# A recurrent-attention and expert kernel: TensorE's loop written out, two small products turned round, a bias folded into its weights

## The chip, the cores and the metric

The kernel runs on one core of one Trainium2 chip. The metric is the device time of one execution, in microseconds (us). Three runs of the kernel before took 659.94, 659.37 and 651.79 us: a median of 659.37. A fourth execution was profiled; it took 653.42 us, and its span from the first to the last instruction is 651.6 us.

The engines are named as in the profile: PE (TensorE, matmuls; PEld is its weight load), DVE (VectorE), ACT (ScalarE), POOL (GpSimd), SP (SyncE, which here issues every DMA).

## The reference

x holds 32 sequences of 256 tokens with 128 channels, in fp32. Two layers are computed. In both, `xn = layernorm(x)`, and the layer ends as `x = x + s * silu(f)`.

```python
# layer 0, s: a gated recurrence, 2 heads of 64 (here rewritten as products over levels of blocks)
w = sigmoid(xn0 @ Wx @ Ww + bw); k = xn0 @ Wk; v = xn0 @ Wv; r = sigmoid(xn0 @ Wr)
state = (1 - w_t) * state + k_t v_t^T ;  out_t = r_t . state ;  s = out @ Wo
# layer 0, f: 8 experts, the best 2 of each token
probs = sigmoid(xn @ router_w.T); top_w, sel = top_k(probs, 2); top_w /= sum(top_w)
f = sum_e cw[t, e] * (relu(xn @ w1_e)**2 @ w2_e)
# layer 1, s: linear attention, 16 heads of 8
q = relu(xn @ Wq.T + bq); k = relu(xn @ Wk.T + bk); v = xn @ Wv.T + bv
out = (q . sum_n k v^T) / max(q . sum_n k, 1e-6);  s = layernorm(out + xn) * gamma + beta
# layer 1, f: xn mixed with the token before it (zero before the first)
xr = mu_r*xn + (1-mu_r)*xn_prev;  xk = mu_k*xn + (1-mu_k)*xn_prev
f = sigmoid(xr @ Wr.T) * (relu(xk @ Wk.T)**2 @ Wv.T)
```

## The kernel before

The 8192 tokens are worked through in 8 turns of 1024. A turn has two lanes, g = 0 and 1, each with 512 tokens (4 tiles of 128, two sequences). All tiles of a lane have their own buffers; eight PSUM banks are used, four for each lane (`c0`, `c1`, `h`, `y`). Which product fills a bank, and in which order, stands in one table (`FILLS`); a product waits until the one before it in its bank is drained. Every wait is a semaphore count, and each engine's order of work is written by hand.

A turn has three stages, and the stages of two turns are interleaved:

- **front** (of turn i+1): layer norm, transposes of xn and zn, the products for routing (L397, one 8-column result per token tile), decay, k, r (L381), values (L388), the diagonal of the recurrence (`diag`, L406, one 2-column result per tile) and level 0 of it (L428). On DVE: `front_route` (top 2, their share), `front_root`, `front_stats` (statistics for turn i+2), `front_diag`.
- **main** (of turn i): eight steps, each with one level of the recurrence (L428, L436, L441) and one expert in both lanes (L450 to L452 in, L459 out). DVE scales each expert's hidden values (L891), ACT squares them (L646), DVE and POOL grow r and k by a level (L882, L1209). Then the mix of the recurrence (L478).
- **tail** (of turn i): layer 1. xn1 is transposed (L376), ACT copies it to SBUF (L747) and scales it twice (L750, L751), PE makes q (L563) and k, v (L570 and L571), ffn_k (L381), ffn_r (L388), the sums over k and v (L489), ffn_v and the context (L498).

On PE a turn is: main(i), front_products(i+1) beginning with route, tail_turned(i), front_values(i+1), tail_start(i), diag(i+1), tail_ffn(i), tail_sums(i), front_level(i+1), tail_end(i). PE, ACT, DVE, POOL and SP each run their own instruction stream. Turn 0 and turn 7 are written out in all five; PE's turns 1 to 6 are one loop body (L619).

The k, v product adds its bias with an extra matmul: a ones matrix times `bkv_two`, the bias split into a high and a low fp32r part, accumulated ahead of the real product (L570). It is done 8 times in a turn. `bkv_two` and `ones` are made once, by five DVE operations at the start (L1110 to L1118).

Routing and diagonal load each tile of the tokens as weights (128 columns) and stream the small matrix past it (8 or 2 columns), so their results have tokens on partitions, which is the form that DVE wants next. ACT drains routing into `probs` (L685); DVE takes the diagonal straight from PSUM (L961).

In the tail, DVE's order is: x1 (L1001 to L1012), its moments, xn1 (L854), front_route (from L901), the shift (L1025, L1026), front_root, statistics and diag of lane 0, then of lane 1, then the masks on the k, v sums (L1033, L1035), grow r, f2, context.

Of the kernel before, what the change touches and what calls it, by code (L numbers as in the profile page):

```python
# [29 lines left out]
ALU = mybir.AluOpType  # L30
ACT = mybir.ActivationFunctionType
F32 = mybir.dt.float32
# [12 lines left out]
LEVELS = 7  # L45
BLK = 32
# [17 lines left out]
EARLY = {"WxT": P, "Ww": P, "WvT0": P, "Wo": P, "ident": P, "Wk0": P, "Wr0": P, "routerT": E,  # L64
         "head_cols": NH, "ln_g": 1, "ln_b": 1, "bw": 1, "bq": 1, "mu_r": 1, "mu_k": 1}
# [30 lines left out]
def build(nc, x, w, out):  # L96
# [3 lines left out]
    with ExitStack() as ctx:  # L100
# [26 lines left out]
        ones = sb("ones", [P, P], F32R)  # L127
        bkv_hi = sb("bkv_hi", [P, 2 * P], F32R)
        bkv_lo = sb("bkv_lo", [P, 2 * P], F32R)
        bkv_two = sb("bkv_two", [P, 2 * P], F32R)  # L130
# [39 lines left out]
        probs = lanes("probs", [P, TILES, 16])  # L170
        top = lanes("top", [P, TILES, E])
# [52 lines left out]
        bkv_split = sem("bkv_split")  # L224
# [16 lines left out]
                 "xn1T", "xn1", "xr", "zn"]  # L241
# [120 lines left out]
        def _(pe):  # L362
# [28 lines left out]

            def route(i, g):

                drained(pe, i, g, "xnT")
                writable(pe, i, g, "route")
                for j in range(TILES):
                    last = mm(at("route", g)[:, j * E:(j + 1) * E], xnT[g][:, j * P:(j + 1) * P], WT["routerT"][:],  # L397
                              start=True, stop=True)
                fills(last, g, "route")

            def diag(i, g):

                ready(pe, i, g, "rk")
                writable(pe, i, g, "diag")
                for j in range(TILES):
                    last = mm(at("diag", g)[:, j * NH:(j + 1) * NH], rk[g][:, j * P:(j + 1) * P],  # L406
                              WT["head_cols"][:], start=True, stop=True)
                fills(last, g, "diag")
# [150 lines left out]
            def tail_start(i):  # L559
                for g in both:  # L560
                    ready(pe, i, g, "xn1T")
                    writable(pe, i, g, "q")
                    fills(mm(at("q", g)[:], WT["WqT"][:], xn1T[g][:, :, 1:], start=True, stop=True), g, "q")  # L563
                for g in both:
                    for name, tiles in (("kv_lo", (0, 1)), ("kv_hi", (2, 3))):
                        writable(pe, i, g, name)
                        for m, j in enumerate(tiles):
                            c = 1 + (j % CH) * P
                            o = at(name, g)[:, m * 256:(m + 1) * 256]
                            mm(o, ones[:], bkv_two[:], start=True, stop=False)  # L570
                            last = mm(o, xn1T[g][:, j // CH, c:c + P], WT["WkvT"][:], start=False, stop=True)  # L571
# [30 lines left out]
            pe.wait_ge(bkv_split, 5)  # L602
# [16 lines left out]
            with pe.Fori(1, TURNS - 1) as i:  # L619
                turn(i)  # L620
# [750 lines left out]
```

## Time and profile before

| | us | share of the span |
|---|---|---|
| profiled execution | 653.42 | |
| its span | 651.6 | |
| PE busy (PEld busy) | 583.3 (497.2) | 90% (76%) |
| DVE busy | 494.8 | 76% |
| ACT busy | 396.7 | 61% |
| POOL busy | 350.7 | 54% |
| granted TensorE clock, mean | 0.956 of full speed | |
| instruction packets, queue q8 | 46, 0.75 MB | |

Busy shares are means over stages with different limits. In the timeline, a group's start is that of its first instruction; matmuls overlap, so the cost of a group is best taken from its start to the start of the next one. An fp32 matmul appears as two records, an fp32r one as a single record. What a wait is put down to is inferred; "issue" means that the profile shows nothing for which the engine waited.

### The profile page before, as it was taken

What the parts mean: (1) busy time and instruction counts of PE and PEld (TensorE: products, weight loads), DVE (VectorE), ACT (ScalarE), POOL (GpSimd) and SP (SyncE); (2) the same over time, 40 slices, a digit from 0 to 9 for tenths busy, and PEclk for the clock granted to TensorE, in tenths of its full rate; (3) what the DMA queues carried; (4) which work ended last, traced back from release to release, by engine and by line L of the source; (5) the groups of instructions that cost most, each with busy time, mean ns of one, the idle gap of its engine ahead of it and who ended that gap; (6) DMA issues with size and microseconds to landing.
All of it is one profiled execution on the core that took longest, in us unless ns stands there. A gap on an engine that the chain in (4) does not pass through costs nothing. (4 is left out here: it accounts for less than half of the span.)

```text
span 651.6 us, 17683 instructions
## 1 busy us (share of the span) xinstructions
PE 583.3 (90%) x6246; PEld 497.2 (76%) x6246; DVE 494.8 (76%) x1526; ACT 396.7 (61%) x830; POOL 350.7 (54%) x383
## 2 busy tenths in 40 slices
PE   4789999999999996999989999799977999999680
PEld 4479977897888975898878978589765897789570
DVE  5886597979798794778889797587964879597645
ACT  4646484686757683666837966367753677537251
POOL 5784058544695257652595456552664526574205
PEclk9889999999999998999999999799996999999795
DMA  7072015403341204403043024221152311460101
GB/s 238 4 216 80 4 32 153 110 3 97 98 117 46 76 22 132 113 20 98 21 143 97 16 80 133 59 75 39 59 134 66 69 33 33 133 131 2 33 1 33
DMA packets 47485, 49.59 MB, mean 76 GB/s; under 512 B 5952, under 2 KB 30528, under 8 KB 47296
## 3 DMA queue, kind: packets, MB, share of 16 engines
q1 hardware_dynamic: 47424, 48.72, 26.5%
q8 instruction: 46, 0.75, 0.5%
q14 instruction: 15, 0.12, 0.1%
HBM read 44.24 MB, written 4.46 MB: 75 GB/s over the span
## 5 line engine op out<-in xcount | busy, mean ns | idle before, releaser
L646 ACT ACTIVATE act_sq<-u 128x512 f32<-128x512 f32 x128 | 76.6, 625 | 127.4 <-DVE u L891 100.2
L1209 POOL TENSOR_TENSOR kF<-kF,tot 128x256 f32<-128x256 f32 x96 | 93.2, 990 | 86.5 <-PE bank_c L428 54.2
L459 PEld LDWEIGHTS bank_y<-late,act_sq 128*128 128x128 f32 x1024 | 124.3, 192 | 5.4
L459 PE MATMUL bank_y<-late,act_sq 128*128 128x128 f32 x1024 | 124.7, 275 | 0.0
L891 DVE SCALAR_TENSOR_TENSOR u<-bank_h,cw_b 128x512 f32<-128x512 f32 x128 | 83.7, 683 | 37.7 <-PE bank_h L452 37.3
L882 DVE TENSOR_TENSOR rF<-rF,tot 128x512 f32<-128x512 f32 x96 | 86.4, 934 | 17.5 <-PE bank_c L436 11.7
L450 PE MATMUL bank_h<-xnT_hi,w_hi 128*128 128x512 f32 x128 | 60.9, 476 | 3.3 <-DVE att L1055 2.4
L1180 POOL TENSOR_TENSOR rs<-ve,minus_half 128x4 f32<-128x4 f32 x32 | 32.5, 1017 | 54.4 <-DVE ve L850 54.3
L428 PE MATMUL bank_c<-rF,kF 128*32 128x32 f32 x2560 | 33.7, 204 | 29.5 <-issue 25.5
L428 PEld LDWEIGHTS bank_c<-rF,kF 128*32 128x32 f32 x2560 | 28.3, 115 | 35.6 <-issue 31.2
L1281 POOL TENSOR_TENSOR o_out<-att,x 128x512 f32<-128x512 f32 x16 | 20.8, 1298 | 64.2 <-DVE att L1077 64.2
L451 PE MATMUL bank_h<-xnT_hi,w_lo 128*128 128x512 f32 x128 | 52.7, 412 | 0.0
L452 PE MATMUL bank_h<-xnT_lo,w_hi 128*128 128x512 f32 x128 | 52.6, 411 | 0.0
L1238 POOL TENSOR_TENSOR xnT_lo<-u,xnT_hi 128x512 fp32r<-128x512 f32 x16 | 20.4, 1296 | 45.1 <-ACT xnT_hi L697 45.1
L450 PEld LDWEIGHTS bank_h<-xnT_hi,w_hi 128*128 128x128 f32 x128 | 25.3, 198 | 16.1 <-issue 5.5
L478 PE MATMUL bank_h<-vw,a_diag 128*128 128x128 f32 x256 | 33.8, 275 | 0.0
L714 ACT ACTIVATE att<-ysum,bias_y,rs 128x128 f32<-128x128 f32 x64 | 26.2, 482 | 11.9 <-DVE bias_y L1067 11.9
L1272 POOL TENSOR_TENSOR ysum<-att,xn 128x512 f32<-128x512 f32 x16 | 21.5, 1365 | 19.6 <-DVE att L1055 19.6
L478 PEld LDWEIGHTS bank_h<-vw,a_diag 128*128 128x128 f32 x256 | 31.2, 192 | 0.0
L1033 DVE TENSOR_TENSOR kvm<-bank_y,late 128x256 f32<-128x256 f32 x16 | 6.8, 425 | 32.0 <-PE bank_y L489 32.0
L452 PEld LDWEIGHTS bank_h<-xnT_lo,w_hi 128*128 128x128 f32 x128 | 25.5, 199 | 6.2
L381 PE MATMUL bank_c<-act_sq,early 128*128 128x512 f32 x64 | 30.1, 592 | 0.0
(158 smaller groups left out, 1462.5 us busy)
## 6 DMA issues: line engine op xcount, KB each, us to landing
cw_b<-cw_rows SPq DMA_DIRECT2D x128, 256.0 KB, 4.3
x_in<-x SPq DMA_DIRECT2D x16, 256.0 KB, 3.1
x_res<-x SPq DMA_DIRECT2D x16, 256.0 KB, 2.9
out<-o_out SPq DMA_DIRECT2D x16, 256.0 KB, 2.2
late<-in_late SPq DMA_DIRECT2D x1, 1024.0 KB, 7.9
cw_rows<-rootT SPq DMA_DIRECT2D x64, 4.0 KB, 1.4
vw<-in_w SPq DMA_DIRECT2D x1, 512.0 KB, 6.4
early<-in_early SPq DMA_DIRECT2D x1, 456.0 KB, 5.5
```

The source lines that it names most:

```text
L381: fills(mm(at(name, g)[:], weight, moving, start=True, stop=True), g, name)
L428: last = mm(ps[b:b + BLK, j * BLK:(j + 1) * BLK], kF[g][:, tokens], q, start=True, stop=True)
L450: mm(o, w1_hi[:, cols], xnT_hi[g][:], start=True, stop=False)
L451: mm(o, w1_lo[:, cols], xnT_hi[g][:], start=False, stop=False)
L452: fills(mm(o, w1_hi[:, cols], xnT_lo[g][:], start=False, stop=True), g, name)
L459: last = mm(at("moe", g)[:, j * P:(j + 1) * P], act_sq[g][:, j * P:(j + 1) * P], w2[:, e, :], start=(e == 0 and j == 0), stop=(e == E - 1) ...
L478: last = mm(o, s, v, start=(n == 0), stop=(n == len(parts) - 1))
L646: af(act_sq[g][:], u[g][:], ACT.Square).then_inc(done["act_sq"][g], 1)
L882: tt(right, right, left_tot, ALU.mult).then_inc(done["rF_level"][g], 1)
L891: drains(stt(u[g][:], at(f"h{e}", g)[:], 0.0, cw_b[n][g][:], ALU.max, ALU.mult), g, f"h{e}")
L1180: tt(rs[g][:], ve[g][:], minus_half[:, 0, :], ALU.pow).then_inc(done[name][g], 1)
L1209: tt(left, left, pairs(g, l)[:, :, 1:2].to_broadcast([P, G // (2 * half), half]), ALU.mult).then_inc(done["kF_level"][g], 1)
```

## The change

It has four parts. (1) PE's six inner turns are written out as straight code in place of the loop; the other engines keep theirs. (2) Routing and diagonal load the small matrix, padded to 32 columns, as weights, and stream the tokens; four matmuls of 128 columns each write one 32-partition quarter of PSUM. Their results have tokens along the free dimension, so DVE transposes them back in 32x32 blocks. (3) The bias of k and v goes into the weights: the rows of xn1 have zero mean, so the weights are freed of their column mean, xn1T is stored plus 1, and the weights get bias/128 added; q gets its weight without mean for the same reason. The shifted copies xk and xr subtract what the 1 adds. (4) At the start five bias operations of DVE give way to other ones, and PE makes the means.

```diff
+Q = 32
-EARLY = {"WxT": P, "Ww": P, "WvT0": P, "Wo": P, "ident": P, "Wk0": P, "Wr0": P, "routerT": E,
-         "head_cols": NH, "ln_g": 1, "ln_b": 1, "bw": 1, "bq": 1, "mu_r": 1, "mu_k": 1}
+EARLY = {"WxT": P, "Ww": P, "WvT0": P, "Wo": P, "ident": P, "Wk0": P, "Wr0": P, "routerT": Q,
+         "head_cols": Q, "ln_g": 1, "ln_b": 1, "bw": 1, "bq": 1, "mu_r": 1, "mu_k": 1}
@@ PE
+            def quarter_products(name, g, weight, tokT):
+                tokens = tokT[:].rearrange("p (j q t) -> p q j t", j=TILES, q=P // Q) 
+                for q in range(P // Q):
+                    last = mm(at(name, g)[q * Q:(q + 1) * Q, 0:P], weight, tokens[:, q], start=True, stop=True)
+                fills(last, g, name)
 def route(i, g):
-                for j in range(TILES):
-                    last = mm(at("route", g)[:, j * E:(j + 1) * E], xnT[g][:, j * P:(j + 1) * P], WT["routerT"][:],
-                              start=True, stop=True)
+                quarter_products("route", g, WT["routerT"][:], xnT[g])
 def diag(i, g):
-                for j in range(TILES):
-                    last = mm(at("diag", g)[:, j * NH:(j + 1) * NH], rk[g][:, j * P:(j + 1) * P],
-                              WT["head_cols"][:], start=True, stop=True)
+                quarter_products("diag", g, WT["head_cols"][:], rk[g])
@@ tail_start
-                    fills(mm(at("q", g)[:], WT["WqT"][:], xn1T[g][:, :, 1:], start=True, stop=True), g, "q")
+                    fills(mm(at("q", g)[:], w_q[:], xn1T[g][:, :, 1:], start=True, stop=True), g, "q")
...
-                            mm(o, ones[:], bkv_two[:], start=True, stop=False)
-                            last = mm(o, xn1T[g][:, j // CH, c:c + P], WT["WkvT"][:], start=False, stop=True)
+                            last = mm(at(name, g)[:, m * 256:(m + 1) * 256], xn1T[g][:, j // CH, c:c + P], w_kv[:],
+                                      start=True, stop=True)
@@ PE, before turn 0
-            pe.wait_ge(bkv_split, 5)
+            pe.wait_ge(loaded, 32)
+            pe.wait_ge(mean_set, 1)
+            writable(pe, 0, 0, "moe")
+            mm(bank["y"][0][:, 0:P], mean_of[:], WT["WqT"][:], start=True, stop=True)
+            mm(bank["y"][0][:, P:3 * P], mean_of[:], WT["WkvT"][:], start=True, stop=True).then_inc(mean_mm, 1)
+            pe.wait_ge(qkv_set, 3)
...
-            with pe.Fori(1, TURNS - 1) as i:
+            for i in range(1, TURNS - 1):
                 turn(i)
@@ ACT
-                    drains(af(probs[g][:, :, 0:E], at("route", g)[:, 0:TILES * E].rearrange(
-                        "p (j e) -> p j e", e=E), ACT.Sigmoid), g, "route")
+                    drains(af(probsT[g][:], at("route", g)[:, 0:P], ACT.Sigmoid), g, "route")
...
-                    af(xn1T[g][:, :, 1:], now, ACT.Copy).then_inc(done["xn1T"][g], 1)
+                    af(xn1T[g][:, :, 1:], now, ACT.Identity, bias=1.0).then_inc(done["xn1T"][g], 1)
...
-                    af(xk[g][:], now, ACT.Copy, scale=WT["mu_k"][:])
-                    drains(af(xr[g][:], now, ACT.Copy, scale=WT["mu_r"][:]), g, "xn1T")
+                    af(xk[g][:], now, ACT.Identity, bias=less_k[:], scale=WT["mu_k"][:])
+                    drains(af(xr[g][:], now, ACT.Identity, bias=less_r[:], scale=WT["mu_r"][:]), g, "xn1T")
@@ DVE, front_route
                 for g in both:
                     drained(dve, i, g, "route")
-                    stand_alone(dve)
+                    last = nc.vector.transpose(probs_q[g][:].rearrange("p j q -> p (j q)"), probsT[g][:])
+                front_step(i, last)
+                stand_alone(dve)
+                for g in both:
+                    nc.vector.tensor_copy(probs[g][:, :, 0:E], probs_q[g][:, :, 0:E])
                     for j in range(TILES):
-                        last = nc.vector.max(top[g][:, j, :], probs[g][:, j, 0:E])
+                        last = nc.vector.max(top[g][:, j, :], probs_q[g][:, j, 0:E])
@@ DVE, front_diag
                 full(dve, i, g, "diag")
+                nc.vector.transpose(diag_q[g][:].rearrange("p j q -> p (j q)"), at("diag", g)[:, 0:P]
+                                    ).then_inc(done["diag_q"][g], 1)
+                ready(dve, i, g, "diag_q")
...
-                ins = nc.vector.copy_predicated(a_blk[g][:].rearrange("p j h t -> p (j h) t"), m, d)
+                ins = nc.vector.copy_predicated(a_blk[g][:], m, d)
@@ DVE, start of the program
+            ts(less_k[:], WT["mu_k"][:], 1.0, 1.0, ALU.mult, ALU.subtract)
+            ts(less_r[:], WT["mu_r"][:], 1.0, 1.0, ALU.mult, ALU.subtract)
...
-            nc.vector.tensor_copy(bkv_hi[:], ROW["bkv"][:]).then_inc(bkv_split, 1)
...
-            stt(bkv_two[:], bkv_hi[:].bitcast(F32), WT["ident"][:, 0:1], bkv_lo[:].bitcast(F32),
-                ALU.mult, ALU.add).then_inc(bkv_split, 1)
-            nc.vector.tensor_scalar(ones[:], WT["ident"][:], 0.0, 1.0, ALU.mult, ALU.add).then_inc(bkv_split, 1)
             front_root(0)
             for g in both:
                 front_diag(0, g)
             start_grow(0)
             for g in both:
                 front_stats(1, g)
+            dve.wait_ge(mean_mm, 1)
+            tt(w_q[:], WT["WqT"][:], bank["y"][0][:, 0:P], ALU.subtract).then_inc(qkv_set, 1)
+            tt(w_kv[:], WT["WkvT"][:], bank["y"][0][:, P:3 * P], ALU.subtract).then_inc(qkv_set, 1)
+            dve.wait_ge(qkv_set, 2)
+            stt(w_kv[:], ROW["bkv"][:], 1.0 / P, w_kv[:], ALU.mult, ALU.add).then_inc(qkv_set, 1)
```

The early load grows by 54 columns of 128 fp32 (27 KB on 456 KB), and `xn1T` starts as ones in place of zeros.

## Rows read from the trace of the kernel before

**Rows 1.** The page, part 1: busy us, share of the span, instructions.
```profile
PE 583.3 (90%) x6246; PEld 497.2 (76%) x6246; DVE 494.8 (76%) x1526; ACT 396.7 (61%) x830; POOL 350.7 (54%) x383
```
**Rows 2.** Timeline of PE, route of turns 1, 2, 3, 7: start us, us, instruction.
```profile
77.97 1.85 PE L397 MATMUL bank_c<-early,u 128*128 128x8 f32 x16
151.64 1.85 PE L397 MATMUL bank_c<-early,u 128*128 128x8 f32 x16
223.92 1.85 PE L397 MATMUL bank_c<-early,u 128*128 128x8 f32 x16
...
537.21 1.85 PE L397 MATMUL bank_c<-early,u 128*128 128x8 f32 x16
```
**Rows 3.** Waits of PE, 90 to 600 us: us in total, times, longest.
```profile
PE bank_c L428 <- issue: 20.0, 6, 5.8
```
**Rows 4.** Windows: busy us of PE, PEld, DVE, ACT, POOL, then clock, DMA.
```profile
258.00:261.00 3.00, 0.50 (x37) 0.40 (x32) 0.00 (x0) 0.00 (x0) 0.73 (x1) 0.50 0.02 5
```
**Rows 5.** DMA queues, 34 to 108, 182 to 254, 254 to 333 us: packets, MB, share.
```profile
q8 instruction: 6, 0.10, 0.5%
...
q8 instruction: 2, 0.03, 0.3%
...
q8 instruction: 7, 0.11, 0.6%
```
**Rows 6.** Timeline of PE, second turn, from front_products to tail_end.
```profile
153.35 1.10 PE L381 MATMUL bank_c<-act_sq,w_decay 128*128 128x512 f32 x2
...
158.58 1.04 PE L376 MATMUL bank_y<-early,xn 128*128 128x128 f32 x8
159.45 3.62 PE L388 MATMUL bank_c<-w_vo,act_sq 128*128 128x256 f32 x16
162.91 1.88 PE L563 MATMUL bank_h<-xn1T,late 128*128 128x512 f32 x4
...
169.04 1.84 PE L406 MATMUL bank_c<-early,rk 128*128 128x2 f32 x16
...
175.70 1.16 PE L489 MATMUL bank_y<-v_tok,k_tok 128*128 128x129 f32 x8 [0.31 <-ACT sig L639]
176.79 0.77 PE L428 MATMUL bank_c<-rF,kF 128*32 128x32 f32 x64
177.48 2.05 PE L388 MATMUL bank_h<-late,act_sq 128*128 128x128 f32 x16
```
**Rows 7.** Timeline of DVE, the same turn: idle before it in brackets.
```profile
147.95 1.28 DVE L1001 TENSOR_TENSOR sig<-bank_y,sig 128x512 f32<-128x512 f32 x2
...
157.51 0.64 DVE L901 MAX8 top<-probs 128x8 f32<-128x8 f32 x8
...
172.65 0.45 DVE L961 COPY_PREDICATED a_blk<-late,bank_c 128x256 f32<-128x256 uint32 x1
175.42 0.42 DVE L1033 TENSOR_TENSOR kvm<-bank_y,late 128x256 f32<-128x256 f32 x1 [2.33 <-PE bank_y L489]
...
176.90 0.42 DVE L1033 TENSOR_TENSOR kvm<-bank_y,late 128x256 f32<-128x256 f32 x1 [0.95 <-PE bank_y L489]
```
**Rows 8.** Groups by line and shape, ACT: busy us, mean ns, idle before.
```profile
L639 ACT ACTIVATE act_sq<-bank_c,early 128x512 f32<-128x512 f32 x16 | 12.5, 782 | 0.3 <-PE bank_c L376 0.3
...
L750 ACT ACTIVATE xk<-bank_y,early 128x512 f32<-128x512 f32 x16 | 11.3, 707 | 0.0
```
**Rows 9.** Timelines of DVE, POOL and PE at the start of turn 0.
```profile
36.83 0.17 DVE L948 TENSOR_SCALAR ve_x<-inv_x 128x4 f32<-128x4 f32 x1
...
34.03 1.64 POOL L1209 TENSOR_TENSOR kF<-kF,decay 128x256 f32<-128x256 f32 x2
...
35.07 1.30 PE L428 MATMUL bank_c<-rF,kF 128*32 128x32 f32 x64 [5.06 <-issue]
```
**Rows 10.** One line's, one tile's instructions, DVE: ns min/median/max, first and last start.
```profile
L936 DVE STREAM_TRANSPOSE rootT<-root x16: 168/191/213, 26.7 to 553.3; 128x32 f32<-128x32 f32 x16
...
L917 DVE TENSOR_TENSOR gap<-probs,rest x16: 178/723/1304, 19.6 to 547.9; 128x32 f32<-128x32 f32 x16
```

More of the change, by code:

```diff
@@ L126, in build @@
         w2 = WT["w2"].rearrange("p (e n) -> p e n", e=E)
[L127 to L130, printed above, removed]
+        mean_of = sb("mean_of", [P, P])
+        w_q = sb("w_q", [P, P])
+        w_kv = sb("w_kv", [P, 2 * P])
+        less_r, less_k = sb("less_r", [P, 1]), sb("less_k", [P, 1])
         w1_hi = sb("w1_hi", [P, E * W], F32R)
@@ L170, in build @@
         probs = lanes("probs", [P, TILES, 16])
+        probsT = lanes("probsT", [P, P])
+        probs_q = lanes("probs_q", [P, TILES, Q])
+        diag_q = lanes("diag_q", [P, TILES, Q])
         top = lanes("top", [P, TILES, E])
@@ L223, in build @@
         prep_done = sem("prep_done")
-        bkv_split = sem("bkv_split")
+        mean_set = sem("mean_set")
+        mean_mm = sem("mean_mm")
+        qkv_set = sem("qkv_set")
         w1_loaded = sem("w1_loaded")
@@ L240, in build @@
                  "rstd1", "rstd2", "s2", "sig0", "sig1", "tot_level", "x1", "xk", "xn", "xnT_hi", "xnT_lo",
-                 "xn1T", "xn1", "xr", "zn"]
+                 "xn1T", "diag_q", "xn1", "xr", "zn"]
         done = {n: sems(n + "_done") for n in names}
@@ L395, in route @@
                 writable(pe, i, g, "route")
-                for j in range(TILES):
-                    last = mm(at("route", g)[:, j * E:(j + 1) * E], xnT[g][:, j * P:(j + 1) * P], WT["routerT"][:],
-                              start=True, stop=True)
-                fills(last, g, "route")
+                quarter_products("route", g, WT["routerT"][:], xnT[g])
             def diag(i, g):
@@ L957, in front_diag @@
                 full(dve, i, g, "diag")
-                d = at("diag", g)[:, 0:TILES * NH].unsqueeze(2).to_broadcast([P, TILES * NH, BLK])
-                m = WT["diag_mask"][:].bitcast(U32).unsqueeze(1).to_broadcast([P, TILES * NH, BLK])
+                nc.vector.transpose(diag_q[g][:].rearrange("p j q -> p (j q)"), at("diag", g)[:, 0:P]
+                                    ).then_inc(done["diag_q"][g], 1)
+                ready(dve, i, g, "diag_q")
+                d = diag_q[g][:, :, 0:NH].unsqueeze(3).to_broadcast([P, TILES, NH, BLK])
+                m = WT["diag_mask"][:].bitcast(U32).unsqueeze(1).unsqueeze(1).to_broadcast([P, TILES, NH, BLK])
                 stand_alone(dve)
-                ins = nc.vector.copy_predicated(a_blk[g][:].rearrange("p j h t -> p (j h) t"), m, d)
+                ins = nc.vector.copy_predicated(a_blk[g][:], m, d)
                 drains(ins, g, "diag")
```

16 lines of the change are left out of this document (5 added, 11 removed).

## The prediction

> **What bounds the kernel now.** I read the page first: PE is busy for 90% of the span [rows 1]. Then PE's timeline, to see how a turn is made up. From one route to the next a turn takes 73.67 us, and the next one 72.28 [rows 2]; in them PE has hardly a gap. But the six turns from 77.97 to 537.21 take 459.24 us, 76.5 each [rows 2], so some are longer. The list of waits says where: six gaps, 20.0 us together, the longest 5.8, all in front of the level product L428, put down to "issue", that is to nothing seen [rows 3]. In one of them all engines stand still but for one short operation of POOL, and the granted clock is at 0.50, the lower of its two levels, 1.2 GHz [rows 4]. PE alone is late there, with no data missing. The DMA view cut by turn fits a late instruction stream: PE's queue brings 6 packets of code in turn 0, 2 in a turn after which the loop's jump back is followed by a gap, and 7 in the turn that begins with this gap [rows 5]. The six gaps stand in pairs at three of the loop's five jumps back; turn 0, the passage into the loop and the passage out of it have none though their code has to be fetched too.
>
> The third view is DVE's timeline in the tail, since PE's own gaps there are small. From 147.95 to 173.0 DVE has no idle time to speak of, and PE's transposes of xn1 at 158.58 [rows 6] start only 1.1 us after DVE's xn1 is ready (its next operation begins at 157.51 [rows 7]). After the diagonal of lane 1 (172.65) DVE waits 2.33 and 0.95 us for PE's k, v sums [rows 7]. And the second of these sums waited 0.31 us for ACT [rows 6]. So in the tail PE, ACT and DVE lie within 1 to 3 us of one another, and what PE saves there is not what the turn saves.
>
> **The change, part by part.** The sum is made against the profiled execution: 653.4 us, span 651.6. The median of the runs, 659.37, is 6.0 above it, and one run 1.6 below; my reading is that runs differ in how many jumps stall (20.0/3 = 6.7 us for one).
>
> *The loop.* An unstalled turn taken at 73.67 gives 442.0 for six, so 17.2 us of the 459.24 are stall; at 72.28 it is 25.6 [rows 2]. I take the 20.0 that the gaps sum to [rows 3], between the two. The slow clock after a gap is in the turn lengths. Straight code needs its 6 or 7 packets in every turn [rows 5], up to 0.11 MB, and turn 0 had no gap with them: price 0. If that cover fails it is the third rival. Term: -20.0, bounds -17 to -26.
>
> *Route and diag on PE.* Now route takes from 151.64 to 153.35, 1.71 us a turn, for eight matmuls [rows 2, 6], and diag as much. The new form is four matmuls of 128 fp32 columns for each lane. A streamed column costs 159.45 to 162.91 = 3.46 us over 8x256 columns, 1.69 ns [rows 6], so 0.216 us for a matmul on its own. From above: the four run one after the other, 0.87 a lane, 1.73 a turn, no gain. From below: all four at once, 0.22 a lane. The nearest row is level 0, which also writes 32-partition quarters from 32-column weights: 32 matmuls of 32 columns in 0.69 us (176.79 to 177.48), 22 ns each where 54 would be due [rows 6]. Quarters do overlap, 2.5 times at these short ones, and longer ones hide more of each start. I take 0.3 a lane: each product falls from 1.71 to 0.6 a turn, 1.1 saved twice. The Trainium skill, "TensorEngine Tiling (Array Packing)", Key Properties, speaks against it: changing the tiling mode drains the engine, and the change adds four such switches a turn. No row isolates that; level 0 carries its own switches inside its 0.69 us.
>
> *The bias matmul.* 64 fp32r matmuls go. Their busy time misleads, since it overlaps. From q to diag it is 169.04 - 162.91 = 6.13 us [rows 6]; q needs 1024 columns, 1.73, and k, v 8x256, 3.46. That leaves 0.94 us a turn saved.
>
> PE is thus relieved by 1.1 + 1.1 + 0.9 = 3.1 us a turn.
>
> *DVE.* New in front_route: two 128x128 transposes, a wait for them, two small copies. The transpose of 128x32 takes 0.19 us [rows 10]; its 96 further columns at 1.35 ns (the 128x512 pair of L1001 takes 1.28 us [rows 7], 1.25 ns a column, and a little more) add 0.12. With overlap of starts I take 0.22 each, 0.1 each copy, 0.1 for the wait: 0.75. In front_diag two transposes out of PSUM and two waits on themselves: 0.65. Together 1.4 us a turn; from below 0.8 (all starts hidden), from above 3.9, if both copies and the wait fall behind an operation of POOL: the subtraction L917 shows what that costs, 178 ns at its shortest, 1304 at its longest [rows 10]. The transpose L936 never shows it (213 at most), so I take the low side. The Trainium skill, "SBUF — State Buffer", Who interferes with whom, says that a copy between SBUF tiles can take the port pair that DVE shares with GpSimd and is then blocked for a whole instruction; it would put the two copies at up to 2.3 us more a turn, and the turn's gain at nothing. No row of this kernel shows such a copy under a busy POOL.
>
> *ACT.* A bias and a scale together cost 782 ns, a scale alone 707 [rows 8]: four activations 0.075 slower, and two (L747) by a like amount: 0.5 us a turn.
>
> *What a turn gains.* Route shorter by 1.1: PE reaches the xn1 transposes at 157.5, which is when xn1 is ready, so all of it counts. DVE's chain now ends at 173.0 + 1.4 = 174.4, still 1.0 before the 175.42 at which it gets the first sums, and 2.5 before 176.90. The second sums wait for ACT. Ahead of them ACT is 1.0 earlier by the route, gets back some 1.4 of short waits for PE's k, v products, and pays 0.5: 1.9 earlier. DVE can take both sums off by about 175.4, against 177.4: 2.0 earlier, and everything up to the next main stage follows it. PE saved 3.1, so it now waits about 1.1 us for ACT and DVE. Seven turns of 2.0: -14. Bounds: 0 a turn (DVE at its upper bound) and 2.4 (ACT pays nothing): 0 to -17.
>
> *The start.* Before, turn 0's first product starts at 35.07, right behind POOL's first growth, which starts at 34.03 and takes 0.8 a lane [rows 9]. (The 5.06 put down to issue is this.) Afterwards PE also waits for `qkv_set`, and DVE does that work behind front_stats(1), whose last operation ends at 37.0 [rows 9]; two subtractions and one multiply-add of up to 256 columns, 0.42 each by L1033 [rows 7] with two waits, make 1.35. PE starts at 38.4: +3.3. Behind PE in that wait stands all of turn 0, so it is paid in full. Bounds +2 to +6: above, because DVE's start also has transposes. The five dropped operations lay ahead of a wait for POOL and give nothing. The larger early load: 27 KB more, at most 0.3, behind ACT's xn: 0.
>
> *The last tail.* PE alone sets it from xn1 to the context; the bias matmuls give 1.2 there (0.9, and a start). Term: -1.2.
>
> Sum: 653.4 - 20.0 - 14 + 3.3 - 1.2 = 621.5 us; I say 622. Against the median of 659.37 that is -5.7%.
>
> **The rivals.** (A) *The tail eats the gain.* DVE or ACT is the bound there, and the 3.1 us of PE turn into waits. For it: DVE without idle time from 147.95 to 173.0, two copies in the middle of POOL's work. Against: 3.28 us of waits behind it. Turn gain 0: 622 + 14 = 636. Chance 0.18, with half of it (629) in between.
> (B) *The gaps are not the jump's.* Then writing out takes nothing away: 622 + 20 = 642. Against it: no gap at any passage without a jump. Chance 0.05.
> (C) *Straight code starves PE, the other side.* At every passage from tail to main, where transfers of expert weights for tokens are densest, the next packet comes late, seven times rather than three. At 6.7 us each: 622 + 47 = 669, 1.4% slower than the median; at the longest, a gap of 5.8 with its partner of 2.5, 8.3: 622 + 58 = 680, 3.1% slower. It makes the kernel slower by 2% (above 672.6) from 7.2 us a passage on. Against it: turn 0 into turn 1 and turn 6 into turn 7 are straight code, and show none. Chance 0.03.
> (D) *Quarters don't overlap.* PE gains 0.9 a turn, some of which ACT's cost takes: 0.7 a turn, 622 + 9 = 631. Chance 0.07, against the 22 ns above.
> The Trainium skill, "Runtime: NRT & Kernel Launch", Instruction fetch mechanics, says that a taken branch forces a fetch of its target while sequential code is fetched ahead; by it (B) and (C) are out. The trace agrees in the gaps, though two of five jumps show none.
>
> **How the numbers follow.** The forecast, 616 to 628, has 0.60; below 616 (DVE slips past POOL, stalls worth 26) 0.07. The range must leave out no more than 0.2: from 614 to 637 it takes the forecast, (A) and (D) and leaves (B), (C) and what lies beneath. A measurement of this kernel can tell about 2% from no change, 646.2 to 672.6. Faster by more: the forecast, (A), (B), (D), 0.93. Within: part of (C) and of a mixture of (A), (B), 0.04. Slower: 0.03.
>
> **What would show it.** No gap put down to issue in front of L428 past turn 0, and six route-to-route turns within 1.5 us of each other at 71 to 72. Route and diag at about 0.6 a turn on PE. DVE's wait before L1033 shrunk to about 1. A wait of PE at L489 for ACT of about 1 us, where 0.31 stood. L428 of turn 0 at about 38.4. Runs that lie closer together than before. The prediction is wrong if gaps stay without a jump, if DVE has new waits on POOL in front_route, or if a turn stays above 73.

## The result and the profile after

The kernel after takes 629.5 us (629.26, 629.22, 630.66 and 629.73), against 659.08 for the kernel before on the same chip (four runs, 651.79 to 659.94): a ratio of 0.958, interval 0.951 to 0.965. Forecast were 622 us and a range of 614 to 637. The profiled execution took 629.26 us, its span 627.5, which is 24.1 less than before. The mean granted clock is 0.973, against 0.956. Beside the experiments the kernel before fell into a slower state of the chip in three of eight executions (e1 to e4), one of seven (e5 to e8) and four of seven (e9 to e12), and each ratio is to the others, so that those of e9 to e12 rest on three.

Part 1 of the page of the kernel after (busy us, share, instructions), to be read beside [rows 1]:

```profile
PE 561.7 (90%) x6186; PEld 464.8 (74%) x6186; DVE 515.3 (82%) x1575; ACT 398.1 (63%) x830; POOL 360.7 (57%) x383
```

PE lost 21.6 us of busy time and DVE gained 20.5. That DVE line already says more than the forecast did: it had DVE at 1.4 us a turn, some 11 in all.

**Where the 24.1 us came from.** A turn is best measured from one decay product (the first instruction of L381, now L387, right behind route) to the next. It starts at 79.67 and 538.91 before, six turns in 459.24; after, at 83.07 and 515.95, six turns in 432.88. So the start lost 3.4, the six turns gained 26.4, and the end from there gained 1.1 (112.69 to 111.55). One by one the turns after take 71.34, 73.71, 71.36, 73.67, 71.41 and 71.39; before, 73.68, 72.27, 79.15, 73.66, 78.70 and 81.78.

Timeline of PE in the first of these six turns (start us, us, instruction, idle before), answering to [rows 6], which are from the second:

```profile
82.16 0.65 PE L402 MATMUL bank_c<-u,early 128*32 128x128 f32 x16
83.07 1.10 PE L387 MATMUL bank_c<-act_sq,w_decay 128*128 128x512 f32 x2 [0.27 <-ACT probsT L696]
...
92.63 1.88 PE L570 MATMUL bank_h<-xn1T,w_q 128*128 128x512 f32 x4
...
97.89 0.64 PE L402 MATMUL bank_c<-rk,early 128*32 128x128 f32 x16
98.47 1.12 PE L387 MATMUL bank_y<-xk,late 128*128 128x512 f32 x2
...
102.83 1.16 PE L496 MATMUL bank_y<-v_tok,k_tok 128*128 128x129 f32 x8 [0.59 <-ACT sig L650]
104.46 1.16 PE L496 MATMUL bank_y<-v_tok,k_tok 128*128 128x129 f32 x8 [0.47 <-ACT sig L650]
```

PE's own savings are there: route 0.64 where 1.71 stood, diag 0.58 (97.89 to 98.47), and from q to diag 5.26 where 6.13 stood. What is new are waits for ACT: 0.27 behind route, 0.59 and 0.47 before the two k, v sums, where 0.31 stood once. The list of PE's waits from 80 to 590 us (us in total, times, longest) answers to [rows 3]; the row of 20.0 us has become one of 1.3:

```profile
PE bank_y L496 <- ACT sig L650: 7.5, 14, 0.6
PE bank_h L505 <- DVE f L1060: 5.3, 7, 1.8
...
PE bank_c L435 <- issue: 1.3, 2, 0.7
```

Timeline of DVE in the same turn, answering to [rows 7]; the first seven rows are front_route's and front_diag's new work, then come the two masks on the k, v sums and a growth of r that matters later:

```profile
87.78 0.50 DVE L910 STREAM_TRANSPOSE probs_q<-probsT 128x128 f32<-128x128 f32 x2
88.42 1.21 DVE L914 COPY probs<-probs_q 128x32 f32<-128x32 f32 x1
...
89.82 1.03 DVE L914 COPY probs<-probs_q 128x32 f32<-128x32 f32 x1
...
101.67 0.31 DVE L973 STREAM_TRANSPOSE diag_q<-bank_c 128x128 f32<-128x128 f32 x1
102.13 1.30 DVE L979 COPY_PREDICATED a_blk<-late,diag_q 128x256 f32<-128x256 uint32 x1
...
105.43 0.31 DVE L973 STREAM_TRANSPOSE diag_q<-bank_c 128x128 f32<-128x128 f32 x1
105.89 0.45 DVE L979 COPY_PREDICATED a_blk<-late,diag_q 128x256 f32<-128x256 uint32 x1
106.23 0.42 DVE L1051 TENSOR_TENSOR kvm<-bank_y,late 128x256 f32<-128x256 f32 x1
...
106.66 0.41 DVE L1051 TENSOR_TENSOR kvm<-bank_y,late 128x256 f32<-128x256 f32 x1
...
115.23 2.64 DVE L893 TENSOR_TENSOR rF<-rF,tot 128x512 f32<-128x512 f32 x2
```

The timeline of POOL in the same turn shows what lies beside the three long ones:

```profile
88.32 2.50 POOL L1245 TENSOR_TENSOR rk<-r_sig,kF 128x512 f32<-128x512 f32 x2 [1.61 <-ACT r_sig L650]
90.77 2.50 POOL L1250 TENSOR_TENSOR rd<-r_sig,decay 128x512 f32<-128x512 f32 x2
...
101.85 2.68 POOL L1255 TENSOR_TENSOR xnT_lo<-u,xnT_hi 128x512 fp32r<-128x512 f32 x2 [3.13 <-ACT xnT_hi L707]
```

A copy of 128x32 elements takes over 1 us when POOL is in one of its products, and front_route takes 8.0 us (87.78 to 95.81) instead of 6.5 (157.51 to 164.05 before). All instructions of a line over the whole execution (ns min/median/max, first and last start) tell the kinds apart:

```profile
L914 DVE COPY probs<-probs_q x16: 156/1030/1583, 16.2 to 522.7; 128x32 f32<-128x32 f32 x16
...
L979 DVE COPY_PREDICATED a_blk<-late,diag_q x16: 447/456/1297, 28.4 to 533.7; 128x256 f32<-128x256 uint32 x16
...
L910 DVE STREAM_TRANSPOSE probs_q<-probsT x16: 266/288/313, 15.6 to 521.3; 128x128 f32<-128x128 f32 x16
```

The transposes are never held; the copy nearly always is. DVE's `den` (L919), behind the copies, is held too: 0.90 and 1.23 us in this turn, where 0.17 and 0.16 stood before.

### The profile page after: what moved, and what is told of

The parts are those of the page before. It is cut to its first block and busy times, and to the rows that moved or that the text cites. A ratio compares the mean times of both kernels' runs of the same rounds, so it can differ in the third digit from the quotient of the medians.

```text
span 627.5 us, 17359 instructions
## 1 busy us (share of the span) xinstructions
PE 561.7 (90%) x6186; PEld 464.8 (74%) x6186; DVE 515.3 (82%) x1575; ACT 398.1 (63%) x830; POOL 360.7 (57%) x383
## 5 line engine op out<-in xcount | busy, mean ns | idle before, releaser
L1226 POOL TENSOR_TENSOR kF<-kF,tot 128x256 f32<-128x256 f32 x96 | 90.1, 958 | 63.6 <-PE bank_c L443 32.3
L893 DVE TENSOR_TENSOR rF<-rF,tot 128x512 f32<-128x512 f32 x96 | 87.8, 948 | 15.3 <-PE bank_c L443 11.7
L902 DVE SCALAR_TENSOR_TENSOR u<-bank_h,cw_b 128x512 f32<-128x512 f32 x128 | 83.5, 682 | 17.8 <-PE bank_h L459 17.3
L457 PE MATMUL bank_h<-xnT_hi,w_hi 128*128 128x512 f32 x128 | 59.0, 461 | 5.6 <-DVE att L1073 4.2
L458 PE MATMUL bank_h<-xnT_hi,w_lo 128*128 128x512 f32 x128 | 51.1, 399 | 0.0
L459 PE MATMUL bank_h<-xnT_lo,w_hi 128*128 128x512 f32 x128 | 51.1, 399 | 0.0
L1238 POOL TENSOR_TENSOR share<-share,plus_half 128x8 f32<-128x8 f32 x16 | 28.1, 1770 | 16.6 <-DVE share L929 16.6
L1289 POOL TENSOR_TENSOR ysum<-att,xn 128x512 f32<-128x512 f32 x16 | 25.1, 1588 | 19.2 <-DVE att L1073 19.2
L1255 POOL TENSOR_TENSOR xnT_lo<-u,xnT_hi 128x512 fp32r<-128x512 f32 x16 | 21.2, 1348 | 22.8 <-ACT xnT_hi L707 22.8
L387 PE MATMUL bank_c<-act_sq,early 128*128 128x512 f32 x64 | 30.1, 592 | 0.0
L785 ACT ACTIVATE sig<-f 128x512 f32<-128x512 f32 x16 | 9.9, 631 | 30.8 <-DVE f L1060 30.8
```

Of the source, the lines that this page charges most:

```text
L387: fills(mm(at(name, g)[:], weight, moving, start=True, stop=True), g, name)
L457: mm(o, w1_hi[:, cols], xnT_hi[g][:], start=True, stop=False)
L458: mm(o, w1_lo[:, cols], xnT_hi[g][:], start=False, stop=False)
L459: fills(mm(o, w1_hi[:, cols], xnT_lo[g][:], start=False, stop=True), g, name)
L893: tt(right, right, left_tot, ALU.mult).then_inc(done["rF_level"][g], 1)
L902: drains(stt(u[g][:], at(f"h{e}", g)[:], 0.0, cw_b[n][g][:], ALU.max, ALU.mult), g, f"h{e}")
```

## The experiments

Each was timed in three rounds beside the kernel before; a ratio is to that. The kernel after was not run again beside them, and chips differed, so a difference to its 629.5 is less firm than a ratio; the readings rest on the turn lengths of the profiled executions. Turns are counted from one decay product to the next.

**e1_loop_only**: the kernel before, with PE's loop alone written out.

```diff
-            with pe.Fori(1, TURNS - 1) as i:
+            for i in range(1, TURNS - 1):
```

> The kernel before with one edit: PE's inner six turns written out as straight code. Theory J (the gaps are the jump's): no gap put down to issue ahead of the level products of the six inner turns, turns of 72.3 to 73.7 us, and the profiled 653.4 less 20: 633.4 us, runs within 1.5 us of one another. The other three parts together are then worth about 4 us (629.5 measured with them). Rival S (shorter and different code is what takes the gaps away, not the missing jump): gaps stay, time 650 to 660.

636.06 us (ratio 0.970, interval 0.964 to 0.975). Its turns: 73.68, 73.66, 73.67, 73.68, 72.29, 73.66. Its waits of PE hold one row of "issue" from 80 to 590 us:

```profile
PE bank_c L428 <- issue: 6.0, 7, 0.9
```

None over 0.9 is left. The six turns fall from 459.24 to 440.64: the loop was worth 18.6 us in the turns (17.3 in the whole span, since the first decay product comes 1.3 later here) and 20.7 by the medians. Of the 26.4 us that the turns gained, the other three parts gave the remaining 7.8. The seven waits are of two kinds, which the section on the prediction tells apart: five of 0.84 to 0.94 are for DVE's growth, and two, of 0.59 and 0.77, are for code.

**e2_loop_kept**: the kernel after, with the loop back (the same edit, backwards).

> The changed kernel with PE's loop put back. Theory J: gaps at some of the five jumps back, 6.7 us for each, so 645 to 655 us, with runs several us apart. Rival S: no gaps, 629 to 631 us.

642.42 us (0.980, 0.974 to 0.986), under the 645 to 655 expected: the loop costs 12.9 here, 11.2 of it in the six turns. Turns: 71.27, 71.26, 79.87, 71.27, 79.15, 71.29. Two stall, not three, and by the same two gaps; PE's timeline:

```profile
259.33 0.73 PE L435 MATMUL bank_c<-rF,kF 128*32 128x32 f32 x35 [5.78 <-issue]
262.23 0.65 PE L435 MATMUL bank_c<-rF,kF 128*32 128x32 f32 x29 [2.17 <-issue]
```

The DMA view cut by turn (packets of PE's code, MB, share) for 108 to 182, 254 to 331 and 404 to 482 us:

```profile
q8 instruction: 7, 0.11, 0.6%
...
q8 instruction: 9, 0.15, 1.0%
...
q8 instruction: 9, 0.15, 0.9%
```

In the turns between them, 182 to 254 and 331 to 404, there is no packet at all. So one pass over the loop's body runs from code that is already there, and the next waits for its first packets. That is the pairing of [rows 5], and it upholds the fetch as the cause. It is no strict alternation: in the kernel before, the last two stalls, which end at 409.5 and 491.1, stand in passes that follow each other, each with 9 packets. The result lies lower than expected because one stall fewer and no turn of 73.7 occurred.

**e3_no_copy**: the kernel after without DVE's two copies; the operations that read `probs` read `probs_q`.

```diff
-                    nc.vector.tensor_copy(probs[g][:, :, 0:E], probs_q[g][:, :, 0:E])
-                        last = nc.vector.match_replace(rest[g][:, j, :], pick[g][:, j, :], probs[g][:, j, :], 0.0)
+                        last = nc.vector.match_replace(rest[g][:, j, :], pick[g][:, j, :], probs_q[g][:, j, 0:16], 0.0)
-                    last = tt(gap[g][:], probs[g][:, :, 0:E], rest[g][:, :, 0:E], ALU.subtract)
+                    last = tt(gap[g][:], probs_q[g][:, :, 0:E], rest[g][:, :, 0:E], ALU.subtract)
```

> The changed kernel without DVE's two copies into probs in front_route: the replacement and the subtraction read probs_q. Theory P (DVE is the tail's bound, and its new operations stand behind POOL's): the copies take 1.2 and 1.0 us where 0.1 of work is; without them front_route ends up to 2 us earlier, a turn falls by 1 to 1.5 us, the kernel to 619 to 623 us. Rival A (ACT is the bound, as its two waits by PE at the k, v sums of 0.59 and 0.47 us suggest): DVE only waits longer for the sums, the kernel stays within 1 us of 629.5.

625.63 us (0.954, 0.948 to 0.960), 3.9 less than after: the direction is right, the size below the 7 to 10 expected. The one quick turn is 70.60, 0.76 less than after's 71.36. But the other five are 72.0. In those DVE's growth of r for the second level meets POOL's `ysum` (in the last two of them PE has waited 1.43 and 0.98 us for code just before). First the timeline of DVE, then that of POOL:

```profile
113.90 3.81 DVE L893 TENSOR_TENSOR rF<-rF,tot 128x512 f32<-128x512 f32 x2
```

```profile
114.06 2.50 POOL L1288 TENSOR_TENSOR ysum<-att,xn 128x512 f32<-128x512 f32 x2
```

An earlier DVE moved into another operation of POOL.

**e4_early_set**: the kernel after; PE's mean products before front_values(0), DVE's three weight operations before front_root(0).

```diff
@@ DVE, start of the program
+            dve.wait_ge(mean_mm, 1)
+            tt(w_q[:], WT["WqT"][:], bank["y"][0][:, 0:P], ALU.subtract).then_inc(qkv_set, 1)
...
             front_root(0)
...
             for g in both:
                 front_stats(1, g)
-            dve.wait_ge(mean_mm, 1)
-            tt(w_q[:], WT["WqT"][:], bank["y"][0][:, 0:P], ALU.subtract).then_inc(qkv_set, 1)
...
```

> The changed kernel with the making of w_q and w_kv moved: PE's two products of means ahead of front_values(0), DVE's three operations ahead of front_root(0). Theory W (PE's first turn waits for DVE's weights behind front_stats): turn 0's level 1 starts at about 35.5 rather than 39.05, the kernel at 626 us. Rival: PE waits for POOL's growth of k anyway (it ends at 36.7), which leaves 2.5 us: 627 us. No effect on the turns in either.

621.94 us (0.948, 0.943 to 0.954), 7.5 less than after. Turn 0's first product starts at 36.17 where it was 39.05 after, and the first decay product at 81.12, 2.0 sooner. A further 4.7, which neither theory of the expectation had, come from the turns: all six take 71.35 to 71.40, and the two of 73.7 are gone. Nothing inside a turn was edited; only where DVE and POOL stand to each other when turn 1 begins.

**e5_old_route**: the kernel after with routing as before (128 token columns as weights, `af(probs[g][:, :, 0:E], ...)`, no transposes and no copies).

```diff
-                quarter_products("route", g, WT["routerT"][:], xnT[g])
+                for j in range(TILES):
+                    last = mm(at("route", g)[:, j * E:(j + 1) * E], xnT[g][:, j * P:(j + 1) * P],
+                              WT["routerT"][:, 0:E], start=True, stop=True)
```

> The changed kernel with routing as before (tokens loaded as weights, no transpose and no copy on DVE). Theory P (DVE, held up by POOL at the shared tiles, ends the tail): PE gives back 0.8 us a turn, which its waits before the k, v sums cover, DVE is 1.5 us shorter in front_route; a turn stays at 71 to 71.5 or falls, the kernel at 624 to 630 us. Rival A (PE and ACT set it): 0.8 us more in seven turns, 635 us.

634.08 us (0.967, 0.960 to 0.974), 4.6 more than after, where 624 to 630 was expected; the rival's 635 is nearer. Its turns are 73.04 four times, 74.88 and 73.42. Beside e3 it shows what the turned route is worth: in both, DVE reaches the context 27.1 behind the decay product and its growth takes 3.8 in the held turns, but e5's turns are 1.0 longer, 0.8 of it between route and the decay product (1.70 for 0.92). Against the quick turns of the kernel after comes DVE's growth, held in four turns, and a wait for code of 1.89 and 1.73 in the other two. The expectation had neither. PE's waits:

```profile
PE bank_c L438 <- issue: 8.8, 8, 1.9
```

**e6_old_diag**: the kernel after with the diagonal as before.

```diff
-                quarter_products("diag", g, WT["head_cols"][:], rk[g])
+                for j in range(TILES):
+                    last = mm(at("diag", g)[:, j * NH:(j + 1) * NH], rk[g][:, j * P:(j + 1) * P],
+                              WT["head_cols"][:, 0:NH], start=True, stop=True)
-                nc.vector.transpose(diag_q[g][:].rearrange("p j q -> p (j q)"), at("diag", g)[:, 0:P]
-                                    ).then_inc(done["diag_q"][g], 1)
-                ready(dve, i, g, "diag_q")
```

> The changed kernel with the diagonal as before. Theory P: DVE loses two transposes, two waits and the 0.85 us by which its masked copy, now with two inputs in SBUF, stood behind POOL: 1.7 us a turn; PE's 1.1 us more lie where it waits 0.59 and 0.47 us for ACT. A turn falls by about 1 us, the kernel to 620 to 624 us. Rival A: unchanged at 629 to 631 us or up to 5 us slower.

624.25 us (0.954, 0.947 to 0.961): 5.3 less than after. So in this kernel the turned diagonal costs, although it takes 1.1 us a turn off PE. DVE's masked copy is 0.45 in both lanes again, and the first mask on the sums starts at 105.38 instead of 106.23. Its turns: 70.63, 71.00, 72.26, 71.01, 71.92, 71.02. PE's waits show that what the turned form saved on PE had gone into waiting for ACT (7.5 us in 14 waits after):

```profile
PE bank_y L499 <- ACT sig L653: 2.2, 7, 0.3
```

**e7_old_bias**: the kernel after with the bias of k, v as before (ones matmul, `bkv_two`, its five DVE operations, ACT's copies without a bias).

```diff
-                            last = mm(at(name, g)[:, m * 256:(m + 1) * 256], xn1T[g][:, j // CH, c:c + P], w_kv[:],
-                                      start=True, stop=True)
+                            o = at(name, g)[:, m * 256:(m + 1) * 256]
+                            mm(o, ones[:], bkv_two[:], start=True, stop=False)
+                            last = mm(o, xn1T[g][:, j // CH, c:c + P], WT["WkvT"][:], start=False, stop=True)
```

> The changed kernel with the bias of k and v as before: ones times bkv_two, no weights made at the start, xk, xr, xn1T without a bias on ACT. Theory P: the eight matmuls (0.95 us a turn) end ahead of the same waits for ACT and DVE and cost little, ACT is 0.5 us a turn shorter, the start 2 to 3 us: 625 to 628 us. Rival A, PE's k, v products are on the path: 7 times 0.9 more and 1.2 in the last tail, less 2: 635 us.

628.07 us (0.959, 0.951 to 0.967), 1.4 less than after, which is within the spread of these runs. The first decay product is at 79.91, 3.2 sooner; a quick turn takes 71.78 instead of 71.36, but the six together, of which two are held here as well, only 0.3 more (433.20 against 432.88). What lies behind the last decay product takes 2.3 more (113.89 against 111.55). As placed, the part costs 3.2 at the start and gives nearly all of it back behind the turns, not in them.

**e8_both_mended**: e3 and e4 together.

> The changed kernel with both mends: no copies in front_route, and the weights made before front_root(0). If the two add up as turns and start: turns at 70.6 (DVE's growth of r ahead of POOL's sum) or 72.0 (behind it), as without the copies, the start 2 us earlier: 622 to 624 us. If the port between DVE and POOL falls out another way, all turns at 70.6: 617 us. The start alone gave 621.9.

621.15 us (0.948, 0.941 to 0.954), no better than e4 alone at 621.94. Turns: 72.02, 70.64, 70.63, 70.62, 72.92, 71.86. The quick turn is e3's, but half of the turns are held: the first at DVE's growth, the last two first by waits for code of 1.87 and 1.27 us.

**e9_late_sum**: the kernel after, with POOL's `ysum` put off by two steps of main.

```diff
-                        if last_out and n == 0:
+                        if last_out and n == 2:
```

> The changed kernel with one step of POOL moved: the sum of attention and xn1 (128x512, two tiles read) comes two levels later in main, at n = 2. In the traces so far DVE's growth of r for level 1 stands 1.3 to 2 us behind it (a pair takes 2.64 us in the quick turns, 3.33 in the slow, where 1.3 of work is). Theory Q (who gets to the shared tiles first there makes a turn quick or slow): with the sum gone the pair takes 1.3 to 1.5 us, all turns are quick, 71.4 us or up to 1 us less, the kernel at 618 to 625 us. Rival: the block comes back two levels later, against DVE's next growth, and PE waits there: 627 to 631 us.

626.24 us (0.961, 0.952 to 0.969), 3.3 less than after, and between the two theories (618 to 625, or 627 to 631). Turns: 71.02 to 71.07 five times, 72.68 once. DVE's growth at the same place, from the timeline of DVE, stood at 2.64 after and is now short:

```profile
115.54 1.55 DVE L893 TENSOR_TENSOR rF<-rF,tot 128x512 f32<-128x512 f32 x2
```

**e10_mended_diag**: e8 with the old diagonal.

> Both mends, and the diagonal as before. If the gains add as busy time of DVE does: 621.2 less 3 to 5, 616 to 618 us. If PE is the bound by now (it runs 1.1 us more of diag a turn, and the turns were at 70.6 at best): 620 to 623 us, nothing gained.

624.8 us (0.957, 0.952 to 0.962): missed. Gains that were seen singly did not add: four of its six turns are 72.0 to 72.1, two 70.6 to 70.7. Two of the four are held by the growth, and in the other two PE waits 1.97 and 1.00 us for code. The waits of PE have 6.6 us of "issue" in front of the level product where e6 had 2.3:

```profile
PE bank_c L438 <- issue: 6.6, 7, 2.0
```

**e11_mended_late**: e8 with the late `ysum` of e9.

> Both mends and the late sum. Theory Q: all turns at 70.6 or less, which takes the 1.4 us of each of the three slow turns and the level's own wait: 613 to 617 us. Rival as in the late sum alone: 620 to 622 us.

618.14 us (616.02 to 618.3; ratio 0.945, interval 0.940 to 0.950). It is the fastest version run, 11.4 us under the kernel after, and still above the 613 to 617 expected. Turns: 70.51 to 70.58 five times, and one of 72.57. DVE's growth at the second level, from its timeline:

```profile
111.29 1.33 DVE L893 TENSOR_TENSOR rF<-rF,tot 128x512 f32<-128x512 f32 x2
```

**e12_mended_diag_late**: e11 with the old diagonal.

> Both mends, the late sum and the diagonal as before. With PE as bound, it is 1.1 us a turn, 7 us, slower than the same without the old diagonal; with DVE and ACT as bound it is equal or up to 5 us faster than that one: 609 to 615 us.

619.57 us (0.950, 0.941 to 0.958), where 609 to 615 was expected; turns of 70.52 to 70.83 and one of 72.6: the same as e11. With the collisions out of the way the form of the diagonal makes no difference that these runs can tell.

## Why the prediction was right, and where its sum was off

**The loop** (-20.0, bounds -17 to -26): right, 18.6 in the profiled turns (e1). The cause stands too: the kernel after fetches 6 or 7 packets in every turn without such a gap, and the loop's stalls come back with the loop (e2). Rival B is out. C is out as a price, but not as a mechanism: ten of the twelve kernels with written-out code wait for code now and then, as told below. And a turn without a stall isn't free of other waits, which is why the sum of the six gaps, 20.0, is not what the turns gave. The kernel before has this row as well:

```profile
PE bank_c L428 <- DVE rF L882: 2.2, 2, 1.1
```

These are two waits of 1.1 us for DVE's growth of r, in its unstalled turns of 73.68 and 73.66; the unstalled turn of 72.27 has none, and neither have the stalled ones. Against turns of 73.67 the three stalls cost 18.6, against one of 72.27 they cost 22.8; e1 has the growth held in five of its six turns.

**PE's savings** (3.1 us a turn): right. Route 1.71 to 0.64, diag to 0.58, forecast 0.6 each; the bias matmuls 0.87 for 0.94. Quarters overlap; rival D is out.

**ACT** (+0.5 a turn): the groups by line and shape of the kernel after, which answer to [rows 8]:

```profile
L760 ACT ACTIVATE xk<-bank_y,less_k,early 128x512 f32<-128x512 f32 x16 | 12.8, 797 | 0.0
...
L757 ACT ACTIVATE xn1T<-bank_y 128x512 f32<-128x512 f32 x16 | 8.8, 599 | 11.3 <-PE bank_y L382 11.3
```

0.09 more for each of four (xk 797 for 707 ns, xr 804 for 716), as forecast within 0.02; the constant bias on xn1T costs nothing (599 for 598).

**The term that failed: seven turns of 2.0 us, -14.** The six turns gave 7.8 beyond the loop, 1.3 each. The step behind it said that DVE could take both sums off 2.0 us earlier in the turn. Counted from route's first product, as there, the mask on the second sums starts at 24.50 after (106.66 - 82.16) and at 25.26 before (176.90 - 151.64, [rows 2, 7]): 0.8 earlier, and all of that is route's. Counted from the decay product it is 23.59 and 23.55, no earlier at all. What failed in that step is DVE's price of 1.4 us. front_route became 1.5 longer (0.75 forecast). In front_diag two lanes take 1.65 and 0.80 where a masked copy alone takes 0.34, so 1.77 more (0.65 forecast). Together 3.3, near the upper bound of 3.9, which was for both copies falling behind POOL. They do, and `den` and the masked copy of lane 0 with them. The 3.28 us of waits that should have covered it are gone, and no more than that.

I chose the low side because the transposes are never held, which stayed true, and let that stand for the copies too. The Trainium skill, "SBUF — State Buffer", Who interferes with whom, had said that a copy between SBUF tiles can be blocked for a whole instruction of GpSimd, and the trace agrees: 156 ns at its shortest, 1030 in the middle. The 2.3 us a turn that the forecast had worked out by it came to 1.5, as the operations behind (the subtraction, now L932) became quick in turn, 0.29 for two where [rows 10] have 0.72 in the middle for one. A quick turn still gained: 72.28 before, 71.36 after, 0.9, most of it route's (1.71 to 0.91 with the new wait). e3, without the copies, has 70.60. Two of the signs by which the forecast would be wrong have come with this: DVE waits on POOL in front_route, and two turns stay above 73. The time lies in the range all the same because the loop, the largest term, was right, and because the range had been stretched to take rival A.

**Quick turns and held ones.** Another part of the missing gain is in two turns of 73.7 instead of 71.4. The timeline of DVE has them apart by whom POOL holds. Of the second of the six turns, held:

```profile
163.50 1.31 DVE L920 COPY pick<-top 128x8 f32<-128x8 f32 x1
...
173.20 1.28 DVE L963 TENSOR_SCALAR ve_x<-inv_x 128x4 f32<-128x4 f32 x1
...
174.85 1.14 DVE L979 COPY_PREDICATED a_blk<-late,diag_q 128x256 f32<-128x256 uint32 x1 [0.15 <-DVE diag_q L973]
...
188.21 3.33 DVE L893 TENSOR_TENSOR rF<-rF,tot 128x512 f32<-128x512 f32 x2
```

And of PE in the same turn:

```profile
182.02 0.76 PE L505 MATMUL bank_h<-kvm,qT 128*128 128x144 f32 x4 [1.83 <-DVE f L1060]
...
191.64 0.46 PE L435 MATMUL bank_c<-rF,kF 128*32 128x32 f32 x32 [0.69 <-issue]
```

In the quick first turn the same small operations take 0.16 and 0.17 us (L920 and L963), DVE reaches the context 1.6 sooner (110.64 - 83.07 = 27.57, against 183.62 - 154.41 = 29.21), and the growth takes 2.64. 1.6 and the 0.69 in front of the level product make up the 2.3 of the turn. What PE calls "issue" here is that growth, which the same wait in the kernel before has by name: putting POOL's `ysum` two steps off (e9) takes the growth from 2.64 to 1.55 in the quick turns and the wait away from the held one, which still has its 1.83 for DVE's `f` (72.68); a shifted start (e4) takes both held turns away. The kernel before had two kinds of turn as well, 73.67 and 72.28, by the growth alone (3.81 and 2.40 us); the forecast took the longer as the unstalled turn.

**Turns that wait for code.** The longest turn of e11 (72.57, the fifth) has neither hold. PE's timeline there:

```profile
388.92 0.66 PE L435 MATMUL bank_c<-rF,kF 128*32 128x32 f32 x53
391.19 0.32 PE L435 MATMUL bank_c<-rF,kF 128*32 128x32 f32 x11 [1.60 <-issue]
```

It stops within a row of equal products, 53 done and 11 to go, while DVE has reached the context on time (27.05, as in the turns of 70.5), and its growth comes later, not earlier. The DMA view of 388 to 391.2 us:

```profile
q8 instruction: 1, 0.02, 2.0%
```

That packet of code is under way from 388.85 to 389.85, and PE goes on 1.34 behind its end. It is so each time. In e1, e3 and e5 to e12 there are 27 such gaps, of 0.2 to 2.3 us, nearly all within the 64 products of a level, and each ends 1.3 to 1.6 us behind the end of a packet; so do the second gaps of the loop's stalls (1.3 to 1.4). The waits for the growth stand at the first product of a lane, with no such tie. From 391 to 395 the granted clock of e11 is 0.60, and the turn is 2.0 longer than its neighbours (72.57 for 70.51 and 70.56). The fifth turns of e3, e5, e6, e8, e10 and e12 have a gap at the same place, of 0.9 to 2.0. The kernel after and e4 have none in any turn. So this, and not a collision, is what holds the last long turn of e11 and e12, and it is rival C in small: written-out code is no guarantee against such waits.

So rival A, that the tail eats the gain, was half right: the turns end between its 0 and the forecast's 2.0, and the whole at 629.5, as its half case of 629 has it. As a mechanism it is shown from both sides: DVE relieved makes the kernel faster (e3, e6), and with the collisions gone the turn is about 70.5 whichever form the diagonal has (e11, e12). That it is the same in both speaks against PE alone as the bound. In both, and in the kernel after, PE starts the second k, v sums 21.4 behind the decay product, after a wait for ACT's `sig`: the 1.1 us that the turned diagonal takes off PE are spent waiting there. With the old bias (e7) this point lies at 22.3, so that this part of PE's saving does reach it.

**The start** (+3.3): 3.4 at the first decay product. Timelines of DVE and of PE after, answering to [rows 9]:

```profile
37.93 0.28 DVE L1138 TENSOR_TENSOR w_q<-late,bank_y 128x128 f32<-128x128 f32 x1
38.12 0.41 DVE L1139 TENSOR_TENSOR w_kv<-late,bank_y 128x256 f32<-128x256 f32 x1
38.57 0.42 DVE L1141 SCALAR_TENSOR_TENSOR w_kv<-rows,w_kv 128x256 f32<-128x256 f32 x1
```

```profile
39.05 1.08 PE L435 MATMUL bank_c<-rF,kF 128*32 128x32 f32 x64 [6.44 <-DVE w_kv L1141]
```

39.05 for the forecast's 38.4: DVE came to the three operations 0.9 late, and they took 1.1 for the 1.35 forecast. Of the 4.0 there, 0.6 has come back at the first decay product, behind a route that is 0.8 shorter. 2.0 of the loss was needless (e4).

**The last tail** (-1.2): 0.2, from xn1's transposes to the end of the span 36.61 before and 36.43 after. k, v gave 1.6 there (5.10 to 3.50, ffn_k starting at 624.33 and 600.07), and q took 1.25 back (2.09 to 3.34). PE was idle for 6.0 us before, and the granted clock is at 0.50 when the transposes start, at 614.99 and 591.07. Windows after (us, PE, PEld, DVE, ACT, POOL, clock, DMA, GB/s):

```profile
595.00:596.00 1.00, 1.00 (x3) 0.48 (x2) 0.56 (x1) 1.00 (x3) 0.00 (x0) 0.50 0.00 0
596.00:597.00 1.00, 1.00 (x3) 0.51 (x3) 1.00 (x3) 1.00 (x3) 0.00 (x0) 0.76 0.00 0
```

And before:

```profile
618.00:619.00 1.00, 1.00 (x3) 0.49 (x2) 0.00 (x0) 1.00 (x2) 0.00 (x0) 0.65 0.00 0
619.00:620.00 1.00, 1.00 (x6) 0.53 (x4) 0.83 (x2) 1.00 (x3) 0.00 (x0) 1.00 0.00 0
```

The clock is back at its higher level (2.4 GHz) from about 596.5 after, 5.4 us behind the first transpose, and from about 618.7 before, 3.7 behind it. Those 1.7 us at 1.2 GHz are a loss of up to 0.9, and ACT's slower xk, xr may take some more. No run was made for this alone, but e7, with the old bias, needs 37.79 for the same stretch (589.21 to the end), 1.4 more than the kernel after, near the 1.2 forecast. Its clock comes back later still, 6.4 behind the first transpose, and up to 0.5 of the 1.4 is due to that; some 0.9 is left for the folded bias. So the saving is there, and the comparison with the kernel before hides it.

**What stays open.** Why a packet of written-out code comes late, in the fifth turn above all, and why in the kernel after and in e4 none does; and what moves the return of the clock in the last tail.

## What to carry to other kernels

Price work added to an engine by what stands beside it in time: a small SBUF copy put in the middle of another engine's long elementwise work costs what is left of that engine's instruction, whatever its own length. When engines are within a microsecond or two of each other, relief for the busiest one buys only the slack of the next, and the phase between two engines that get in each other's way can be worth as much as the change; move the colliding operation as well before judging an edit. A loop whose body is straight-line code of a hundred kilobytes can cost more than writing it out, and the written-out code can still wait for its packets. Where a profile names no cause for a gap, see where it lies: here the gaps within a row of equal products were for code, and those at a lane's first product were for another engine.

## What the runs showed of the hardware that was not expected

- A loop body of about 7 to 9 packets of 16 KB can still be loaded in the next pass: 0 packets in the turns 182 to 254 and 331 to 404 of e2. The two later passes that fetch have a stall of 7.9 and 8.6 us (of turn length). In the kernel before, two passes that follow each other both fetch and stall.
- Written-out code waits for its packets too, up to 2.3 us (e7), and PE goes on 1.3 to 1.6 us behind a packet's end (27 gaps in ten kernels).
- Beside a POOL product, DVE's copy of 128x8 took 1.31 us instead of 0.16, its scalar operation on 128x4 took 1.28 instead of 0.17, and a masked copy with both inputs in SBUF up to 1.30 instead of 0.45. Transposes of 128x128 took 0.27 to 0.32 throughout.
- With the start moved by 2 us, two later turns were 2.3 us shorter each (e4).
- Four products of 128 fp32 columns into four partition quarters took 0.29 to 0.32 us, where one after the other would be 0.87.
